# Moving the first dequantizations of a feed-forward stage into attention's rounds, with new places for a weight block, a bank and the blended tile

## The edit

- Unit 0's four dequantizations move from rounds 116 to 119 to rounds 84 to 98, halved, one half every second round; unit 1's B11 from round 122 to halves in 104 and 106, its B12 from 123 to halves in 124 and 125. The other sums and dequantizations of rounds 116 to 127 shift, and unit 1's T4, B21 and T6 move from behind the rounds into round 127.
- Unit 1's B21 is loaded ahead of its B12 into place 0, once product 1 of unit 0 has read it, instead of place 4, which attention's last store had to leave. Unit 3's B12 takes place 4.
- Banks: products 1 and 3 of unit 0 go to bank 7 and product 5 to bank 1, where it was the other way round.
- The blended tile ac has four homes until round 123, then two, instead of two throughout.
- Scales of unit 0 are made in round 76 instead of 110.

```diff
--- before.py
+++ after.py
@@ -199,16 +199,16 @@
 
 
 
-BRING = (0, 1, 2, 3, 7, 5, 6, 4)
+BRING = (1, 3, 2, 4, 7, 5, 6, 0)
 TRING = (8, 9, 10, 11)
-BANKS = (5, 6, 0, 1, 7, 2, 3, 4)
+BANKS = (5, 6, 0, 7, 1, 2, 3, 4)
 
 
 def b_slot(u, jb):
     if u == 0:
         return 8 + jb
     if u == 1:
-        return {B11: 7, B12: 9, B22: 5, B21: 4}[jb]
+        return {B11: 7, B12: 9, B22: 5, B21: 0}[jb]
     return BRING[2 * jb + u % 2]
 
 
@@ -224,7 +224,7 @@
 def unit_bank(u, b):
 
     if u == 0:
-        return {1: 0, 3: 1, 2: 7}[b]
+        return {1: 0, 3: 7, 2: 1}[b]
     if u == 1:
         return {1: 2, 3: 3, 2: 4}[b]
     return BANKS[(6 * (u // 2 - 1) + {1: 0, 3: 2, 2: 4}[b] + u % 2) % 8]
@@ -237,9 +237,8 @@
          ("q", 2, 0), ("q", 2, 1), ("q", 3, 0), ("q", 3, 1)]
 LOADS += [("b", 0, jb) for jb in range(4)] + [("b", 1, B11)]
 LOADS += [("q", h, half) for h in range(4, NH) for half in range(2)]
-LOADS += [("b", 1, B12), ("b", 1, B22)]
-LOADS += [("b", u, jb) for jb in (B11, B12) for u in (2, 3)]
-LOADS += [("b", 1, B21)]
+LOADS += [("b", 1, B21), ("b", 1, B12), ("b", 1, B22)]
+LOADS += [("b", 2, B11), ("b", 2, B12), ("b", 3, B11), ("b", 3, B12)]
 LOADS += [("b", u, jb) for jb in (B22, B21) for u in (2, 3)]
 LOADS += [("b", 2 * d + i, jb) for d in range(2, NU // 2)
           for jb in range(4) for i in range(2)]
@@ -279,6 +278,10 @@
             else:
                 out.append((a + x - c, a + y - c, kind, x))
     return out
+
+
+def ac_of(n):
+    return n % 4 if n < 124 else n % 2
 
 
 N_LOAD = {}
@@ -369,7 +372,9 @@
     A_CT = o
     ct = [sb(f"ct{i}", [128, 128], F32, o + 512 * i) for i in range(2)]
     o += 1024
-    ac = [sb(f"ac{i}", [128, 256], F16, o + 512 * i) for i in range(2)]
+    ac = [sb(f"ac{i}", [128, 256], F16,
+             o + 512 * i if i < 2 else A_WR + 6 * 4096 + 512 * (i - 2))
+          for i in range(4)]
     o += 1024
     A_PT = o
     pt = [sb(f"pt{i}", [128, 6144], BF16, o + 12288 * i) for i in range(2)]
@@ -536,11 +541,13 @@
                     for i in range(2):
                         g.wait_ge(s_ao[i], 16 * 15)
                 elif key[1:] == (1, B21):
+                    g.wait_ge(*produced(0, 1))
+                    g.wait_ge(s_t[2], 1)
+                elif key[1:] == (3, B12):
                     for i in range(2):
                         g.wait_ge(s_ao[i], 16 * 16)
-                elif key[1:] in ((2, B11), (3, B11), (2, B12), (3, B12)):
-                    k = {(2, B11): 1, (3, B11): 2, (2, B12): 4,
-                         (3, B12): 6}[key[1:]]
+                elif key[1:] in ((2, B11), (2, B12), (3, B11)):
+                    k = {(2, B11): 2, (2, B12): 4, (3, B11): 6}[key[1:]]
                     g.wait_ge(*produced(0, k))
                     if k == 2:
                         g.wait_ge(s_t[6], 1)
@@ -697,7 +704,7 @@
                 sy.dma_start_transpose(
                     ath[h % 3][:, b * 256:b * 256 + 256].rearrange(
                         "p (q t) -> p q t", t=128),
-                    ac[b % 2][:, :]).then_inc(s_at[b], 16)
+                    ac[ac_of(n)][:, :]).then_inc(s_at[b], 16)
                 if b == 1 and h >= 2 and h % 2 == 0:
                     heads_out(h // 2 - 1)
                 if n == 60:
@@ -930,8 +937,8 @@
             def bank_free(u, b):
                 d, par = u // 2, u % 2
                 if u == 0:
-                    if b != 2:
-                        t.wait_ge(s_rsrc, N_ROPE[(NH - 1, b)])
+                    if b != 3:
+                        t.wait_ge(s_rsrc, N_ROPE[(NH - 1, 2 * b - 1)])
                 elif u == 1:
                     if b == 1:
                         t.wait_ge(s_sig, 4 * NH)
@@ -1233,7 +1240,7 @@
                                     ).then_inc(s_ls[k], 1)
                     i0 += n
 
-            def dequant(u, jb):
+            def dequant(u, jb, part=None):
                 if u >= NU or not quantized(u):
                     return
                 n, nh = npairs(u), NHALF_OF[jb]
@@ -1243,7 +1250,8 @@
                 v.wait_ge(s_suc, j + 1)
                 c = u % 2 * 256 + nh * 128
                 tile = su16[j % 2] if stage3(u) else sd16[(j - NHP) % 2]
-                segs = ([(0, n)] if stage3(u) else
+                lo, hi = {None: (0, n), 0: (0, 8), 1: (8, 16)}[part]
+                segs = ([(lo, hi)] if stage3(u) else
                         [x[:2] for x in segments(step_of(u))])
                 for i, (a, b) in enumerate(segs):
                     s2 = tile[:, 512 * i + c:512 * i + c + 128]
@@ -1254,7 +1262,8 @@
                             "p (a c) -> p a c", c=128), -8.0,
                         s2.unsqueeze(1).broadcast_to([128, b - a, 128]),
                         ALU.add, ALU.mult)
-                ins.then_inc(s_dq[jb], 1)
+                if part != 0:
+                    ins.then_inc(s_dq[jb], 1)
 
             def blocks_ready(u, *jbs):
                 for jb in jbs:
@@ -1268,7 +1277,10 @@
                     v.wait_ge(*{1: (s_qw, 31), 2: (s_q[1], 31),
                                 4: (s_qw, 32), 6: (s_q[1], 32)}[k])
                 elif u == 1:
-                    if k != 4:
+                    if k == 4:
+                        v.wait_ge(s_at[2], 16 * 31)
+                        v.wait_ge(s_at[3], 16 * 31)
+                    else:
                         v.wait_ge(*produced(0, {1: 0, 2: 3, 6: 5}[k]))
                         v.wait_ge(s_t[{1: 1, 2: 4, 6: 6}[k]], 1)
                 elif u < 4 and k in (1, 2):
@@ -1348,29 +1360,30 @@
 
                 if 8 <= n < 20:
                     x_sum(n - 8)
-                if 116 <= n < 120:
-                    dequant(0, n - 116)
-                if n == 118:
+                if 84 <= n < 100 and n % 2 == 0:
+                    dequant(0, (n - 84) // 4, (n - 84) // 2 % 2)
+                if n in (104, 106):
+                    dequant(1, B11, (n - 104) // 2)
+                if n == 116:
                     t_sum(0, 1)
-                if n == 119:
+                if n == 117:
                     t_sum(0, 2)
-                if n == 120:
+                if 118 <= n < 122:
+                    x_sum(n - 106)
+                if n == 122:
                     t_sum(0, 4)
-                if n == 121:
+                if n == 123:
                     t_sum(0, 6)
-                if n in (120, 121):
-                    x_sum(2 * n - 228)
-                    x_sum(2 * n - 227)
-                if n == 122:
-                    dequant(1, B11)
-                if n == 123:
-                    dequant(1, B12)
-                if n == 125:
+                if n in (124, 125):
+                    dequant(1, B12, n - 124)
+                if n == 126:
                     t_sum(1, 1)
-                if n == 126:
                     dequant(1, B22)
+                    t_sum(1, 2)
                 if n == 127:
-                    t_sum(1, 2)
+                    t_sum(1, 4)
+                    dequant(1, B21)
+                    t_sum(1, 6)
 
             v.memset(epst[:, :], EPS).then_inc(s_eps, 1)
             stats(0)
@@ -1454,11 +1467,13 @@
                         ct[qi][:, :], ALU.mult, ALU.add)
                 ins.then_inc(s_mix, 1)
                 v.wait_ge(s_mix, n + 1)
-                if n >= 2:
-                    v.wait_ge(s_at[(n - 2) % 4], 16 * ((n - 2) // 4 + 1))
+                last = max([m for m in range(n) if ac_of(m) == ac_of(n)],
+                           default=-1)
+                if last >= 0:
+                    v.wait_ge(s_at[last % 4], 16 * (last // 4 + 1))
                 for qi in range(2):
                     ins = v.scalar_tensor_tensor(
-                        ac[p2][:, qi * 128:(qi + 1) * 128], ap(qi, 2),
+                        ac[ac_of(n)][:, qi * 128:(qi + 1) * 128], ap(qi, 2),
                         ww[p2][:, 2 * qi + 1:2 * qi + 2], ct[qi][:, :],
                         ALU.mult, ALU.add)
                 ins.then_inc(s_comb, 1)
@@ -1467,21 +1482,18 @@
                 between_heads(n)
 
             dequant(2, B11)
-            dequant(3, B11)
-            t_sum(1, 4)
-            dequant(1, B21)
-            t_sum(1, 6)
             block12(1)
             gated(0, 1)
             dequant(2, B12)
-            dequant(3, B12)
+            t_sum(2, 1)
             block22(1)
             gated(0, 2)
-            t_sum(2, 1)
+            dequant(3, B11)
+            block11(1)
+            gated(0, 0)
+            dequant(3, B12)
             t_sum(3, 1)
             dequant(2, B22)
-            block11(1)
-            gated(0, 0)
             dequant(3, B22)
 
             for d in range(1, NU // 2):
@@ -1685,7 +1697,7 @@
                     if h < NH:
                         sigmoid(h, b)
                     n = 4 * (h - 1) + b
-                    if n == 110:
+                    if n == 76:
                         scale_up(0)
                     if 120 <= n < 123:
                         snapshot(0, n - 120)
```

## The program it belongs to

```python
def reference(x, Wq, Wk, Wv, Wo, gate_q, gate_s, up_q, up_s, down_q, down_s):
    xn = layernorm(x)                       # x: 1 x 8192 x 4096
    # attention: 32 query heads of 128, one K and one V head, rope,
    # windows of 512 that start every 256 tokens:
    #   attn = sigmoid(scores * scale); attn /= attn.sum(-1)
    #   neighbouring windows are blended with a linear ramp alpha
    a = sliding_window_attn(rope(xn @ Wq.T), rope(xn @ Wk.T), xn @ Wv.T) @ Wo.T
    # feed-forward, 4-bit weights: W = (q - 8) * scale per group of 128 rows
    g = xn @ dequant(gate_q, gate_s)        # 4096 x 11008
    u = xn @ dequant(up_q, up_s)
    return x + a + (silu(g) * u) @ dequant(down_q, down_s)
```

## Where the time went without the edit

| what | us |
|---|---|
| median of 3 runs | 4336.38 (4327.46 to 4343.21) |
| the profiled execution's own time | 4328.84 |
| its span, slowest core | 4327.0 |
| spans of the 8 cores | 4312.7 to 4327.0 |
| TensorE (PE) matmuls busy | 4212.6 (97%) |
| VectorE (DVE) busy | 2907.7 (67%) |
| ScalarE (ACT) busy | 805.0 (19%) |
| chain of waits: share of PE | 90% |
| chain of waits: share of DMA, DVE | 5%, 2% |

### Its profile

One profiled execution on the slowest core, in us unless ns is written; L12 is line 12 of the kernel. 1 busy time (PEld: TensorE's weight loads), 2 busy tenths in 40 slices (PEclk: granted clock), 3 DMA queues, 4 the chain that ended last, 5 costly groups with the idle time before them and its releaser, 6 DMA issues.

```text
span 4327.0 us, 62405 instructions; the slowest of 8 cores (4312.7 to 4327.0 us)
## 1 busy us (share of the span) xinstructions
PE 4212.6 (97%) x21168; PEld 1994.3 (46%) x21232; DVE 2907.7 (67%) x3908; ACT 805.0 (19%) x1212; POOL 676.1 (16%) x1104
## 2 busy tenths in 40 slices
PE   5899999799999999999999999999999999999999
PEld 4555555344444444444444444444444444444444
DVE  6587777767766777677667766664566676776653
ACT  5434334211111111111111111111101111111110
POOL 0000000011111111111111000013332222222332
PEclk8999999999999999999999999999999999999999
DMA  9444453588788878888888555569999999999996
GB/s 280 70 77 87 75 84 70 89 140 139 128 137 141 140 127 137 138 142 131 134 141 141 105 102 106 104 189 175 186 168 182 181 178 182 185 185 186 193 203 127
DMA packets 255941, 614.95 MB, mean 142 GB/s; under 512 B 62352, under 2 KB 102288, under 8 KB 251536
## 3 DMA queue, kind: packets, MB, share of 16 engines
q0 software_dynamic: 141120, 440.47, 65.5%
q1 hardware_dynamic: 114080, 169.65, 13.9%
q10 hardware_dynamic: 432, 0.83, 0.1%
HBM read 844.15 MB, written 148.37 MB: 229 GB/s over the span
## 4 chain that ended last, share of the span: by engine, by line
PE 90%; DMA 5%; DVE 2%; issue 2%; ACT 1%; SPq 0%; DVEq 0%; POOL 0%; POOLq 0%; ACTq 0%
PE ps L998 77%; PE ps L872 8%; DMA wr<-dnq 2%; PE ps L921 2%; PE ps L898 2%; DMA ath<-ac 1%; DVE wr L1251 1%; DMA wr<-wvt 1%; DMA xst<-xs 1%; PE ps L831 0%; DVE ac L1460 0%; PE ps L820 0%; DVE ct L1452 0%; PE ps L854 0%; ACT xnb L1551 0%
## 5 line engine op out<-in xcount | busy, mean ns | idle before, releaser
L998 PE MATMUL ps<-g,wr 128*128 128x512 f16 x16240 | 3516.7, 380 | 21.8 <-DVE rt L1124 6.4
L998 PEld LDWEIGHTS ps<-g,wr 128*128 128x128 f16 x16240 | 1590.6, 98 | 1944.9 <-issue 37.4
L1306 DVE TENSOR_TENSOR wr<-wr,wr 128x2048 f16<-128x2048 f16 (+2 forms) x600 | 697.4, 1184 | 452.2 <-PE ps L998 451.1
L1251 DVE SCALAR_TENSOR_TENSOR wr<-wr,su 128x2048 f16<-128x2048 int16 x344 | 783.8, 2285 | 86.7 <-DMA wr<-gut 86.5
L1251 DVE SCALAR_TENSOR_TENSOR wr<-wr,sd 128x128 f16<-128x128 int16 (+14 forms) x488 | 419.8, 903 | 268.8 <-DMA wr<-dnq 209.7
L639 POOL DMA_DIRECT2D wr<-gut x344 | 183.3, 533 | 1900.2 <-PE ps L998 1508.3
L872 PE MATMUL ps<-g,wr 128*128 128x512 f16 x2048 | 464.3, 380 | 0.0
L872 PEld LDWEIGHTS ps<-g,wr 128*128 128x128 f16 x2048 | 200.6, 98 | 228.9 <-issue 2.8
L630 POOL DMA_DIRECT2D wr<-dnq x240 | 144.0, 611 | 457.2 <-PE ps L998 301.7
L1588 ACT ACTIVATE pt<-ps 128x1536 bf16<-128x1536 f32 x128 | 185.7, 1451 | 8.7 <-PE ps L898 8.7
L1702 ACT ACTIVATE ct<-ps,ww 128x128 f32<-128x128 f32 x256 | 80.3, 364 | 392.4 <-DVE ww L1440 392.4
(11 more groups left out here) (88 smaller groups left out, 1918.5 us busy)
## 6 DMA issues: line engine op xcount, KB each, us to landing
wr<-gut POOLq DMA_DIRECT2D x344, 512.0 KB, 8.8
wr<-dnq POOLq DMA_DIRECT2D x120, 480.0 KB, 15.3
wr<-wqt POOLq DMA_DIRECT2D x64, 512.0 KB, 7.3
dnf<-dnf POOLq DMA_DIRECT2D x64, 512.0 KB, 14.1
pair_in<-lv SPq DMA_DIRECT2D x108, 256.0 KB, 13.0
xst<-xs SPq DMA_DIRECT2D x11, 2048.0 KB, 15.9
lv<-lt SPq DMA_DIRECT2D x43, 512.0 KB, 20.7
g<-lv SPq DMA_DIRECT2D x81, 256.0 KB, 9.7
```

The costliest lines, as they stand in the source:

```text
L998: ins = t.matmul(ubank(u, b), w[:, m * 128:(m + 1) * 128], leaf[:, c * 512:(c + 1) * 512], start=(m == 0 and k in (0, 1, 5)), stop=(m == n ...
L1251: ins = v.scalar_tensor_tensor(w3.rearrange("p (a c) -> p a c", c=128), w3.bitcast(I16).rearrange("p (a c) -> p a c", c=128), -8.0, s2.uns ...
L1306: v.tensor_tensor(out, a, b, ALU.subtract).then_inc(s_t[k], 1)
```

## Forecast, written ahead of the run

TensorE sets the pace, with VectorE about 0.6 us free per round; 27 - 2 - 3 - 4 = 18 us, some 2 more from smaller waits, so 4336 - 20 = 4316 us, 8 times in 10 between 4303 and 4329.

## Measured

Change in run time: -0.9%.

The changed kernel takes 4303.0 us (median of 11 runs), against 4376.3 us for the kernel before in the 11 runs beside it; the ratio is 0.991, 95% interval 0.9888 to 0.9933. In many runs of either kernel the cores of one die had a lower granted clock and took longer, so the ratio leaves those runs out, stretches are read on cores with a mean granted clock over 0.991 (in the last two experiments on cores 0 to 3, with 0.970 to 0.974), and core spans on dies where all four cores had it.

The account below looks back on a forecast made before the run.

Parts of the forecast that it names:

- the handover: Attention to feed-forward, around 750 to 860 us: TensorE's waits and stretched products there make about 27 us to be won.
- 9.9 us that TensorE waited for the blended tile: Last rounds of attention: whole dequantizations of 2.28 us make TensorE wait; 4 us of the 9.9 stay.
- The last block: Unit 1's last block: TensorE's 4.6 us wait goes, its new place coming free some ten rounds before attention's last store.
- stretched products: After the 6.4 us gap a product takes 5.99 instead of 3.62 us, two later alike; an estimated 6 us.
- The rope's bank: Product 1 of unit 0: the 6.4 us rope wait goes, as its new bank is read by no rope.
- The dequantizations: Last rounds: whole dequantizations of 2.28 us make TensorE wait 9.9, 6.4 and 4.6 us.
- The early halves: Ten half dequantizations of 1.14 us, one every second round, just fit 2 x 0.6 us slack; cost 2 us.
- the five sums: Rounds 116 to 120: a 1.2 us sum in each costs 0.6 us more than the slack, 3 us.
- The strongest way to the other side: Halves cost 11.4 us, sums 6, rounds 126 and 127 4.7 each, two transposes 4.6 each, clock 6: 4340 us.
- the 29 won: About 27 us of waits and stretched products at the handover, some 2 us more from smaller waits there.
- The last four rounds: Combinations, a half dequantization each and a transpose wait with two homes remain; 4 of the 9.9 us stay.
- The clock: Products stretched after gaps, an estimated 6 us in all: most should go with the gaps.

Follow-up runs that it names:

- the last two experiments: Changed kernel with unit 1's B21 loaded last, stretches 713.2 against 704.7 us; kernel before with its five first block loads later, rounds 0-3 19.2 us.

## Review

### Why the prediction was right in the handover and too small in all

The prediction said: 4316 us, 20 us won, all of it where attention hands over to the feed-forward stage, after 2 us lost to early half dequantizations. Measured were 4303 us. The ratio of the times, 0.991, amounts to 39 us (29 to 49), and the profiled executions differ by 28.4 us in their slowest cores and by 33.6 us in the mean of all cores from attention's first round to the end of the second unit pair. The direction was right and the size too small.

**The main cause of the outcome.** TensorE waits less for VectorE, in two places. In the handover and the rounds ahead of it (round 84 to the end of the second unit pair) the kernel went from 312.3 to 289.5 us, 22.8 us. Ahead of that, in rounds 0 to 83, it went from 426.1 to 415.2 us, 10.9 us, by the four homes of the blended tile alone. The 3.4 ms behind are 4 us longer, and executions with the same code there differ by up to 10 us (3414 to 3424 us). What of the 39 us goes beyond 33.6 is within the ratio's interval and stays open.

**The step that failed: where the homes of the blended tile act.** The prediction priced them only in the last four rounds, as part of 9.9 us that TensorE waited for the blended tile, and took rounds 0 to 83 as paced by TensorE. It read the pace from two rounds that had no late transpose, and put what other rounds lose at nothing without a row for it. With two homes, a transpose that takes more than about 8.8 us to land, a little under two rounds of 4.8 us, stops VectorE and then TensorE. In the kernel before VectorE waited so on every core, in 4 to 7 rounds and for 9.8 to 16.5 us in all, 5.5 to 14.3 us of it ahead of round 84; round 2 was long on every core, 7.0 to 12.6 us instead of 4.8. Four homes added alone to the kernel before took rounds 0 to 83 from 426.1 to 415.2 us; two homes put back into the changed kernel made them 427.0 us. The row for it, VectorE's write of the blended tile waiting 14.3 us for the DMA, stands in the trace of the kernel before; the prediction used rows from 748 us on only.

**Why the transposes are late.** In the first rounds loads of weights are under way beside them. At round 0 five block loads of 512 KB stood in the queue and the transposes took 13.0 us to land (median of three on one core); with those five loads moved to rounds 18 to 35 and nothing else changed they took 2.8 to 3.4 us (medians of four cores), and the first four rounds 19.2 instead of 25.2 us. That explains 6.0 of the 10.9 us. Nothing was won by moving the loads, as new waits came up at rounds 20 and 28, where they then stood, and one at 60 grew (410.1 against 400.9 us in rounds 4 to 83). For the other 4.9 us, in rounds 4 to 83, the cause of the late landings is not shown. In rounds 4 to 115, 33 of the 39 landings over 8 us are in the round right behind the stores of two finished heads, which go through the transposes' own queue, and only 3 four rounds later, where there are as many weight loads but no store. That points to the stores beside the loads; no run took them away. Four homes don't make the data earlier: in the changed kernel the first transposes still took 11.9 to 16.5 us, but VectorE never waited for one ahead of round 126. The Trainium skill ("DMA: Bandwidth & Descriptors", section "Queues, rings and completion order") says that each DMA engine goes round-robin between the queues that have work, a packet at a time. The trace agrees that they share the engines: around round 0 (150 to 183 us) the queue of GpSimd's loads took 99.2% of the 16 engines' time and the one that carries the transposes 3.4%. With so little work in their queue the transposes took some four times as long as without the block loads.

**The last block (predicted: a wait of 4.6 us goes, with part of 6 us of stretched products).** The mechanism was right and the term too small. With unit 1's B21 loaded behind attention's last store again and dequantized after the rounds, the changed kernel is 8.5 us longer over the stretches, of which 1.8 may be a lower clock of that execution: TensorE waits 6.2 to 8.0 us, since it arrives earlier now, and the product behind the wait takes 1.9 us more in the mean.

**The rope's bank (predicted: 6.4 us go).** Right in kind; with only the banks put back, the wait was 4.2 us and the whole loss 4.3 us, since without late dequantizations the last rope itself comes earlier. Part of the 6.4 us belonged to the dequantizations.

**The dequantizations (predicted: they are what TensorE waits for in the last rounds).** Right. With dequantizations and sums put back late, rounds 116 to 123 take 53.3 instead of 41.0 us, though the rope's wait stays away. Since 3.0 us come back in rounds 84 to 115 and 2.5 in 124 to 126, the kernel is 6.2 us longer.

**The early halves (predicted: 0.2 us each, 2 us) and the five sums (0.6 us each, 3 us).** The sums right, the halves half as dear again. Rounds 84 to 115 take 158.5 instead of 155.5 us with ten halves in them, 3.0 us: a round with a half takes 0.64 us more, and the next one gives 0.3 to 0.4 of that back. Rounds 116 to 120 take 5.47 us each, 0.64 above 4.83. The strongest way to the other side, halves landing with their full length (11.4 us), did not come: 0.6 us of free time per round took most of it. That case was also added up wrongly: its own terms, 42 us against the 29 won, give 4349 us and not 4340.

**The last four rounds (predicted: 4 of 9.9 us stay).** 1.9 us of waits for the blended tile stayed, beside 3.3 us for combinations of products (2.6 before). Rounds 124 to 126 got no shorter, 19.5 against 18.7 us. Of the waits for a transpose with two homes in use one came, 1.7 us in round 126 on one of the eight cores.

**The clock (predicted: most of 6 us goes with the gaps).** Right. From round 116 to the end of unit pair 1, the cores of the kernel before had the lower of the two levels, 1.2 GHz, granted for 17 to 27 us, waits included; those of the changed kernel for 0 to 3.4 us. In the trace of the kernel before three products ahead of the end of unit pair 1 took 5.99, 5.66 and 5.30 instead of 3.62 us, in that of the changed kernel one, 5.30 us.

Undone one at a time, the four parts cost 11.1 (homes), 6.2 (places of the dequantizations), 4.3 (banks) and 8.5 us (block): 30.1 of the 33.6 us by which the two kernels differ from round 0 to unit pair 1. The remaining 3.5 us need more than one part and weren't taken apart. The rope's wait is a case of it, 6.4 us with late dequantizations and 4.2 without; the homes are another, worth 15.3 us when added alone to the kernel before and 11.1 when taken out of the changed one.

### What to carry to other kernels

Where a ring of buffers is drained by DMA, compare the slowest landing, not the median, with the time that the ring gives: here 2.6 to 3.2 us at the median of each core and up to 16.6, against 8.8 us. Look for that wait in the trace of the whole loop, not only in the stretch that the change seems to be about; each part of a diff deserves its own search for rows. Small work of an engine off the critical path fits cheaply into rounds of its leader as long as each piece is no larger than the free time of the rounds up to the next piece (1.14 us into 1.2 cost 0.3), and costs its excess once it is (1.2 us into 0.6 cost 0.64).

### What the runs showed of the hardware

- A DMA transpose of a 128x256 tile took 2.3 us to land at its quickest and 2.6 to 3.2 us at the median of each core in the kernel before, and up to 16.6 us beside 2.6 MB of weight loads issued by another engine. In steady rounds with weight loads of 512 KB and stores of 256 KB beside them, single ones took 9 to 14 us.
- TensorE's granted clock was at 2.4 or 1.2 GHz in the profiled executions of the kernels before and after. In the rows read the clock had fallen where TensorE waited 4.2 to 6.5 us ahead of a product, and once behind two waits of 1.37 and 0.98 us; the product then took 5.3 to 6.0 instead of 3.62 us. A wait of 4.2 to 6.5 us so cost 1.7 to 2.4 us more than itself.
